# Splitting of queries and keys half a batch behind the projections, and one GpSimd product per tile

## What was changed

The splitting of half n - 1 is put into half n, between its tiles, on all engines; the rotated tiles get a second buffer. The values are projected after the next half's input is turned. GpSimd makes the sine part of a tile with one product over all 512 columns, reading each pair of columns backwards, against sines that are stored with alternating sign. The first half has no splitting, and the last splitting stands behind the loop.

```diff
@@ -69,9 +69,10 @@

 def batches(eng, body):

-    for u in range(2):
-        body(0, u, False)
-    with eng.Fori(1, B - 1) as b:
+    for b in range(2):
+        for u in range(2):
+            body(b, u, False)
+    with eng.Fori(2, B - 1) as b:
         for u in range(2):
             body(b, u, False)
     for u in range(2):
@@ -114,7 +115,7 @@
         m = Scope(nc, ctx, "qkv")
         ident = m.sb("ident", [P, P])
         cos, sin = m.sb("cos", [P, KT, D // 2]), m.sb("sin", [P, KT, D // 2])
-        neg_sin = m.sb("neg_sin", [P, KT, D // 2])
+        both_sin = m.sb("both_sin", [P, KT, D // 2, 2])
         w = m.sb("w", [P, CC, 3 * C])
         b_all = m.sb("b_all", [P, 3 * C])
         xin = [m.sb(f"xin{u}", [P, JT, C]) for u in range(2)]
@@ -122,7 +123,7 @@
         qk = [m.sb(f"qk{i}", [P, QK]) for i in range(2)]
         by_cos = [m.sb(f"by_cos{i}", [P, QK]) for i in range(2)]
         by_sin = [m.sb(f"by_sin{i}", [P, QK]) for i in range(2)]
-        roped = m.sb("roped", [P, JT, QK])
+        roped = [m.sb(f"roped{u}", [P, JT, QK]) for u in range(2)]
         rest = [m.sb(f"rest{i}", [P, HALF]) for i in range(2)]
         parts = [m.sb(f"parts{u}", [P, M, SPLITS, HALF], BF16) for u in range(2)]
         va = [m.sb(f"va{u}", [P, JT, H, 2 * D]) for u in range(2)]
@@ -151,6 +152,10 @@
         block = ctx.enter_context(nc.Block())
         CONSTS = 5

+        def first(b, u):
+
+            return isinstance(b, int) and b == 0 and u == 0
+
         @block.sync
         def _(sp):
             sp.dma_start(ident[:, :], c_ident).then_inc(const_in, 16)
@@ -166,15 +171,20 @@
                 if not last:
                     sp.wait_ge(x_turned, CC * (n + 1))
                     sp.dma_start(xin[u][:, :, :], xs[b + 1, u]).then_inc(x_in[u], 16)
+                if not first(b, u):
+                    store_parts(n - 1, b + u - 1, 1 - u)
+                sp.wait_ge(va_set, n + 1)
+                sp.dma_start(v_aug[b, :, u * JT:(u + 1) * JT, :],
+                             va[u][:, :, :, :].rearrange("p j h d -> p j (h d)")).then_inc(v_out[u], 16)
+
+            def store_parts(n, b, u):
                 sp.wait_ge(third_set, M * (n + 1))
                 for c in range(M):
                     dst = q_parts[c // CC, b, c % CC, :, :, u * HALF:(u + 1) * HALF]
                     sp.dma_start(dst, parts[u][:, c, :, :]).then_inc(parts_out[u], 16)
-                sp.wait_ge(va_set, n + 1)
-                sp.dma_start(v_aug[b, :, u * JT:(u + 1) * JT, :],
-                             va[u][:, :, :, :].rearrange("p j h d -> p j (h d)")).then_inc(v_out[u], 16)

             batches(sp, body)
+            store_parts(2 * B - 1, B - 1, 1)
             for u in range(2):
                 sp.wait_ge(parts_out[u], 16 * M * B)
                 sp.wait_ge(v_out[u], 16 * B)
@@ -206,10 +216,11 @@
                                        start=(c == 0), stop=(c == CC - 1))
                 mm.then_inc(v_made, 1)

-            def turn_roped(n, k):
+            def turn_roped(n, k, u):
+                pe.wait_ge(roped_set, JT * (n + 1))
                 at_least(pe, rest_set, M * n + k - 1)
                 for j in range(JT):
-                    mm = pe.transpose(ps_t[:, k % 2, j * P:(j + 1) * P], roped[:, j, k * P:(k + 1) * P], ident[:, :])
+                    mm = pe.transpose(ps_t[:, k % 2, j * P:(j + 1) * P], roped[u][:, j, k * P:(k + 1) * P], ident[:, :])
                 mm.then_inc(r_turned, 1)

             turn(0, 0)
@@ -219,24 +230,26 @@
                 pe.wait_ge(xT_set, CC * (n + 1))
                 for j in range(JT):
                     queries_keys(n, u, j)
-                values(n, u)
+                    if not first(b, u):
+                        turn_roped(n - 1, j, 1 - u)
                 if not (last and u == 1):
                     turn(b + u, 1 - u)
-                pe.wait_ge(roped_set, JT * (n + 1))
-                for k in range(M):
-                    turn_roped(n, k)
+                values(n, u)

             batches(pe, body)
+            for k in range(M):
+                turn_roped(2 * B - 1, k, 1)

         @block.vector
         def _(dve):
             dve.wait_ge(const_in, 16 * CONSTS)
-            dve.tensor_scalar(neg_sin[:, :, :], sin[:, :, :], -1.0, None, ALU.mult).then_inc(sin_set, 1)
+            dve.tensor_scalar(both_sin[:, :, :, 0], sin[:, :, :], -1.0, None, ALU.mult).then_inc(sin_set, 1)
+            dve.tensor_copy(both_sin[:, :, :, 1], sin[:, :, :]).then_inc(sin_set, 1)
             dve.wait_ge(pads_set, 4)

             def biased(n, u, j):
                 dve.wait_ge(qk_made, JT * n + j + 1)
-                at_least(dve, by_sin_set, 2 * (JT * n + j - 1))
+                at_least(dve, by_sin_set, JT * n + j - 1)
                 at_least(dve, cos_set, JT * n + j - 1)
                 dve.tensor_tensor(qk[j % 2][:, :], ps_qk[:, j % 2, :], b_all[:, 0:QK], ALU.add).then_inc(qk_set, 1)
                 dve.wait_ge(qk_set, JT * n + j + 1)
@@ -246,11 +259,11 @@
                                   qk[j % 2][:, :].rearrange("p (h i two) -> p h i two", i=D // 2, two=2),
                                   tile.unsqueeze(1).unsqueeze(3).to_broadcast([P, 2 * H, D // 2, 2]), ALU.mult).then_inc(cos_set, 1)

-            def rotated(n, j):
-                dve.wait_ge(by_sin_set, 2 * (JT * n + j + 1))
+            def rotated(n, j, u):
+                dve.wait_ge(by_sin_set, JT * n + j + 1)
                 dve.wait_ge(cos_set, JT * n + j + 1)
-                at_least(dve, r_turned, M * n)
-                dve.tensor_tensor(roped[:, j, :], by_cos[j % 2][:, :], by_sin[j % 2][:, :], ALU.add).then_inc(roped_set, 1)
+                at_least(dve, r_turned, M * (n - 1))
+                dve.tensor_tensor(roped[u][:, j, :], by_cos[j % 2][:, :], by_sin[j % 2][:, :], ALU.add).then_inc(roped_set, 1)

             def left(n, k, u):
                 dve.wait_ge(first_set, M * n + k + 1)
@@ -264,16 +277,18 @@
                 for j in range(JT):
                     if j + 1 < JT:
                         biased(n, u, j + 1)
-                    rotated(n, j)
+                    rotated(n, j, u)
+                    if not first(b, u):
+                        left(n - 1, j, 1 - u)
                 dve.wait_ge(v_made, n + 1)
                 at_least(dve, v_out[u], 16 * b)
                 dve.tensor_tensor(va[u][:, :, :, 0:D], ps_v[:, :, :].rearrange("p j (h d) -> p j h d", d=D),
                                   b_all[:, QK:3 * C].rearrange("p (h d) -> p h d", d=D).unsqueeze(1).to_broadcast([P, JT, H, D]),
                                   ALU.add).then_inc(va_set, 1)
-                for k in range(M):
-                    left(n, k, u)

             batches(dve, step)
+            for k in range(M):
+                left(2 * B - 1, k, 1)

         @block.scalar
         def _(act):
@@ -290,8 +305,12 @@

             def body(b, u, last):
                 n = 2 * b + u
+                if not first(b, u):
+                    split(n - 1, b + u - 1, 1 - u)
                 if not (last and u == 1):
                     turned(n + 1, 1 - u)
+
+            def split(n, b, u):
                 at_least(act, parts_out[u], 16 * M * b)
                 for k in range(M):
                     act.wait_ge(r_turned, M * n + k + 1)
@@ -301,6 +320,7 @@
                 second(n, M - 1, u)

             batches(act, body)
+            split(2 * B - 1, B - 1, 1)

         @block.gpsimd
         def _(pool):
@@ -309,17 +329,16 @@
             pool.wait_ge(pads_set, 2)
             for u in range(2):
                 pool.memset(va[u][:, :, :, D:D + 1], 1.0).then_inc(pads_set, 1)
-            pool.wait_ge(sin_set, 1)
+            pool.wait_ge(sin_set, 2)

             def swapped(n, u, j):

                 pool.wait_ge(qk_set, JT * n + j + 1)
                 at_least(pool, roped_set, JT * n + j - 1)
-                pairs = qk[j % 2][:, :].rearrange("p (h i two) -> p h i two", i=D // 2, two=2)
-                out = by_sin[j % 2][:, :].rearrange("p (h i two) -> p h i two", i=D // 2, two=2)
-                for odd, angle in enumerate((neg_sin, sin)):
-                    pool.tensor_tensor(out[:, :, :, odd], pairs[:, :, :, 1 - odd],
-                                       angle[:, u * JT + j, :].unsqueeze(1).to_broadcast([P, 2 * H, D // 2]), ALU.mult).then_inc(by_sin_set, 1)
+                pairs = qk[j % 2][:, :]
+                swapped_pairs = bass.AP(pairs.tensor, pairs.offset + 1, [list(pairs.ap[0]), [D, 2 * H], [2, D // 2], [-1, 2]])
+                pool.tensor_tensor(by_sin[j % 2][:, :].rearrange("p (h i two) -> p h i two", i=D // 2, two=2), swapped_pairs,
+                                   both_sin[:, u * JT + j, :, :].unsqueeze(1).to_broadcast([P, 2 * H, D // 2, 2]), ALU.mult).then_inc(by_sin_set, 1)

             def third(n, k, u):
                 pool.wait_ge(second_set, M * n + k + 1)
@@ -327,13 +346,17 @@

             def body(b, u, last):
                 n = 2 * b + u
```

(13 more changed lines are left out.)

## The computation

```python
def _rope(x):                       # x: (8, 16 heads, 1024, 16)
    ...
    x1, x2 = (xr[..., 0], xr[..., 1])
    rot = jnp.stack((-x2, x1), axis=-1).reshape(x.shape)
    return x * cos + rot * sin
...
qkv = x @ w_attn + b_attn           # x: (8, 1024, 256), w_attn: (256, 768)
q, k, v = jnp.split(qkv, 3, axis=-1)
...
q = _rope(q)
k = _rope(k)
att = jnp.einsum('bhqd,bhkd->bhqk', q, k) * (1.0 / np.sqrt(D))
```

## Baseline

| | before |
|---|---|
| time, median of 3 runs | 3342.66 us (3339.25 to 3344.96) |
| the profiled execution's time | 3342.0 us |
| its span | 3340.6 us |
| busy over the whole span: PE, DVE, ACT, POOL | 74%, 69%, 36%, 52% |
| from 18 to 312 us of the span (first stage), busy PE, DVE, ACT, POOL | 237.8, 218.7, 89.6, 216.0 us |

### Its profile

How to read it: one execution, slowest core, us unless ns; L and a number is a source line. 1 busy time by engine, 2 the same in 40 slices (tenths; PEclk the granted TensorE clock), 3 DMA queues, 4 the chain that set the end, 5 groups by cost and what they waited for, 6 DMA issues and landing times. The chain is left out here.

```text
span 3340.6 us, 47934 instructions
## 1 busy us (share of the span) xinstructions
PE 2486.6 (74%) x13282; PEld 1398.0 (42%) x13304; DVE 2299.3 (69%) x3855; ACT 1197.0 (36%) x2079; POOL 1720.7 (52%) x2154
## 2 busy tenths in 40 slices
PE   7885798989999998768876666666438777489644
PEld 4553343333333333246653433333215554465332
DVE  6775687777777777335652999999978999223535
ACT  2332265556556555635542222222111111241113
POOL 6776133333333333323320699999952777337772
PEclk9897699999999999979997888888658888798777
DMA  4455865656556565122211000000013422785214
GB/s 147 158 182 152 184 98 86 94 87 97 89 92 92 88 94 87 38 86 83 84 60 60 0 26 26 30 32 14 13 36 98 129 79 62 260 311 153 62 53 151
DMA packets 283455, 315.08 MB, mean 94 GB/s; under 512 B 56210, under 2 KB 233991, under 8 KB 280196
## 3 DMA queue, kind: packets, MB, share of 16 engines
q1 hardware_dynamic: 260868, 270.39, 34.5%
q0 software_dynamic: 21248, 33.95, 3.3%
q10 hardware_dynamic: 1152, 8.39, 0.6%
HBM read 213.68 MB, written 122.69 MB: 101 GB/s over the span
## 5 line engine op out<-in xcount | busy, mean ns | idle before, releaser
L736 DVE TENSOR_REDUCE att_neg<-att_ps_ring 128x1 f32<-128x512 f32 (+3 forms) x1216 | 748.1, 656 | 289.6 <-PE att_ps_ring L635 253.2
L702 ACT ACTIVATE att_probs<-att_ps_t 128x1024 f32<-128x1024 f32 (+3 forms) x768 | 583.3, 808 | 454.5 <-PE att_ps_t L652 449.7
L632 PE MATMUL att_ps_ring<-att_K,att_Q 96*128 96x512 bf16 (+3 forms) x1536 | 464.5, 345 | 43.0 <-DMA att_V<-v_aug 41.2
L652 PE MATMUL att_ps_t<-att_Q,att_K 99*128 99x512 bf16 (+3 forms) x1536 | 367.0, 335 | 82.2 <-DMA att_Q<-att_neg_rows 77.2
L666 PE MATMUL att_ps_o<-att_probs,att_V 128*32 128x512 f32 (+3 forms) x3072 | 340.9, 516 | 1.7 <-POOL att_probs L609 0.9
L608 POOL TENSOR_TENSOR att_beat<-att_idle 128x1 f32<-128x1 f32 x512 | 99.7, 195 | 427.1 <-ACT att_probs L702 426.2
L632 PEld LDWEIGHTS att_ps_ring<-att_K,att_Q 96*128 96x128 bf16 x1536 | 148.7, 100 | 364.3 <-DVE att_neg L736 218.7
L1339 PE MATMUL ax_ps_in<-ax_wi,ax_xT 128*128 128x512 f32 (+2 forms) x768 | 272.2, 485 | 17.3 <-ACT ax_xT L1399 11.1
L1263 POOL TENSOR_TENSOR ax_pv<-ax_v,ax_pr 128x2048 f32<-128x2048 f32 x60 | 271.9, 4531 | 1.2 <-POOL ax_pr L1285 0.3
L1470 DVE TENSOR_TENSOR ax_prod<-ax_qkd 128x2048 f32<-128x2048 f32 x64 | 226.5, 3550 | 30.9 <-ACT ax_qkd L1414 29.4
L597 POOL TENSOR_TENSOR att_y_sb<-att_o_sb,att_inv_wide 128x512 f32<-128x512 f32 x64 | 79.7, 1266 | 302.8 <-DMA att_inv_wide<-inv_d 302.8
(11 more groups left out here) (240 smaller groups left out, 4638.3 us busy)
## 6 DMA issues: line engine op xcount, KB each, us to landing
q_parts<-qkv_parts SPq DMA_DIRECT2D x64, 384.0 KB, 3.5
att_Q<-q_parts SPq DMA_DIRECT2D x192, 128.0 KB, 6.2
att_K<-q_parts SPq DMA_DIRECT2D x192, 128.0 KB, 6.8
v_aug<-qkv_va SPq DMA_DIRECT2D x16, 1024.0 KB, 6.6
att_V<-v_aug SPq DMA_DIRECT2D x32, 512.0 KB, 10.1
att_inv_wide<-inv_d SPq DMA_DIRECT2D x32, 512.0 KB
ex_wgu<-fn_expert_gate_up_w_dram SPq DMA_DIRECT2D x64, 256.0 KB, 3.9
qkv_xin<-in_L_attn_x_dram SPq DMA_DIRECT2D x16, 512.0 KB, 6.6
```

The costliest lines, as they stand in the source:

```text
L632: mm = pe.matmul(bank[:, at * w:(at + 1) * w], Q[s.slot][0:KROWS, j, i * P:(i + 1) * P], K[s.slot][0:KROWS, j, HALF * c:HALF * c + w], sta ...
L652: mm = pe.matmul(ps_t[:, hp, x, 0:w], K[s.slot][0:KROWS + SPLITS, j, kt * P:(kt + 1) * P], Q[s.slot][0:KROWS + SPLITS, j, q0:q0 + w], star ...
L702: act.activation(probs[:, a % BUFS, 2 * hp:2 * hp + 2, 0:w], ps_t[:, hp, :, 0:w], ACT.Exp, scale=SCALE).then_inc(exp_done, 1)
L736: dve.tensor_reduce(neg[:, c, :].rearrange("p (j i) -> p j i", i=KT)[:, heads.start:heads.stop, i], bank[:, 0:len(heads) * w].rearrange("p ...
```

## Forecast, written ahead of the run

Only the first stage changes, bound by queue order within and between halves: 13 + 15 x 23.5 + 8 = 374 against 16 x 18.3 = 293, so 81 us more. Predicted 3424 us, range 3385 to 3462.

## Measured

Change in run time: +3.1%.

The changed kernel takes 3445.62 us (median of 4 runs, 3444.67 to 3455.88) against 3343.81 us before (4 runs, 3339.25 to 3345.06): a ratio of 1.0309, 95% interval 1.0292 to 1.0327. It is slower by 102 us, 3.1%.

The account below looks back on a forecast made before the run.

Parts of the forecast that it names:

- The ring over GpSimd: First stage, one tile's way round the queues of VectorE, ScalarE and GpSimd: 4.7 us a tile, three steps 14.1 to 15.
- the hand-overs: Waits between engines within one tile's way round the queues: four of about 0.1 us each.
- The switch between halves: First stage, from ScalarE's last second part through input copies and two projections to the next half's first remainder: 8.9 us.
- a lower clock: TensorE, idle longer in each half, may be granted a slower clock, which would add time; no size given.
- The ends: First half without splitting, about 13 us, and the last splitting hanging behind the first stage, about 8 us.
- The 18.3 us of a half before: A half batch's time in the unchanged first stage, from its first and last stores: (311.9 - 35.8 - 2)/15.
- The product: GpSimd's two products of a tile, 0.73 us each, become one, estimated at 1.15 us.
- The other way: If the queues overlap after all: about 16 us per half from VectorE's 12 us and the input switch, near 3310 us.

## Afterwards

### Why the prediction was right, and where its sizes were off

**The main cause.** The change spreads the splitting of one half among the tiles of the next, and the order it gives the queues closes two chains in series. In the first, each tile's sum on VectorE waits for GpSimd's product, which stands in GpSimd's queue behind the third part of the block before, which waits for the remainder that VectorE made a step earlier. In the second, ScalarE copies the next half's input only after its last part of the splitting, so that TensorE waits 4.2 to 6.1 us before each half. A half batch takes 24.83 us instead of 18.27. With only GpSimd's order changed, the product ahead of the third part, the kernel took 3369.29 us (1.0092 of before); with only ScalarE's copies moved ahead of the last second part, 3370.35 us (1.0098); with both, 3321.94 us (0.9949, 95% interval 0.9935 to 0.9963), against 3445.62 us (1.0309) of the change as it was made. The orders are the loss; the same change, with these two put right, is a gain of 18 us.

**The ring over GpSimd.** For the way of one tile round the queues (remainder, second part, third part, product, sum) the prediction gave 4.7 us and up to 0.3 more where VectorE's cosine holds up the third part, 14.1 to 15 us for three steps. The trace shows 4.89, 4.89 and 4.44 us, 14.2 in all. The third part is held up in two of the three steps, 1.60 us instead of 1.16, and the product takes 1.26 us instead of 1.15; against that, the five instructions alone come to 4.86 us, so that the hand-overs, for which the prediction had 0.4 us, add 0.03. So the path is as forecast, and its length came out near because two small errors cancelled.

**The switch between halves.** For the way from a half's last remainder by ScalarE's copies and TensorE's first two projections to the next half's first remainder, the prediction added up 8.9 us. The half shown has 11.6 us, and the mean is 24.83 - 14.2 = 10.6. This is the term that was too small, and the excess is TensorE's: the prediction had the first projection at 1.78, the four transposes behind it at 0.6 and the second projection at 1.78 us, 4.2 in all; in the half shown they take 7.2 us (223.90 to 231.13), with the first projection at 3.78 us (3.20 to 3.78 in all 14 halves), the transposes at 1.06 and the second projection at 2.77. TensorE's granted clock is 0.50 there, from 223.90 to 228.33 us: the lower of its two levels, 1.2 and not 2.4 GHz, after a wait of 4.4 us (some 6 us in four halves). The prediction said that a lower clock would add, and gave no number for it. In the kernel with GpSimd's order changed, a half at a granted clock of 1.00 took 18.44 us and one at 0.92 took 20.18 us with the other engines' work the same: 1.74 us. That the clock makes up all of the 1.7 us missing in the mean is argued from this, and no run shows it by itself. The Trainium skill says in "TensorE: Matmul & The Clock Gate", section "What's actually happening", that the lower clock is the default and that activity releases it; the trace agrees, since with the input copied early TensorE waits 1.62 us, its granted clock in the first projection is 1.00, and the projection takes 1.98 us.

**The ends.** The prediction took 13 us for the first half and 8 us for the splitting behind the last. The last stores come 6.3 us after those before them. The stage is 94.7 us longer, where the prediction summed 81: 15 halves at 24.83 instead of 23.5 us add 20 us, and the shorter ends take 6 back, by the difference of the two. So the forecast of 3424 us was 22 us short, 14 in the stage and 8 behind it, and a part of the miss in the halves was hidden by the ends, which is luck. The 18.3 us of a half before was read with a small slip: 0.57 us is the length of one of a half's four stores and not their distance, which is 0.66 us (309.92 to 311.9 us); the 2 us taken off for them is right.

**The product.** The prediction saw in the one product a small saving of GpSimd's time inside the ring. By itself, in the kernel before, it cost 9 us (3348.80 against 3339.77 us, ratio 1.0033, interval 1.0016 to 1.0050): VectorE's sum waits for the whole product, and its mean goes from 1.09 to 1.48 us. What it costs or saves inside the changed kernel was not run.

**The other way.** The prediction put 3310 us and about 16 us per half as what would come if the ring overlapped after all. With both orders changed it is 3321.94 us and 16.58 us per half, so that estimate of what the interleaving could give was near; the change as made does not reach it. How the 16 us was made up (12 us of VectorE's work and the switch of inputs) is not what was measured: three steps of the ring take 8.8 us and the switch 7.8.

**Left open.** Some 8 us of the longer span lie behind the first stage, in unchanged code, whose length differs between traces of kernels that share it by up to 17 us. Two smaller parts of the change, the values projected behind the turning of the next input and the second buffer of the rotated tiles, were not run by themselves.

### What to carry to other kernels

When work of one step is put between the work of another, write down for each engine what stands ahead of what in its queue, and follow a result through all the queues until it comes back to the first: here VectorE, ScalarE, GpSimd, VectorE, 4.9 us for a step (233.06 to 237.95 us) in which no engine was busy more than 2.9. Issue what depends on nothing recent, such as a product or the next input's copy, ahead of what waits for the result just made; the same instructions then took 124 us less. A copy that lets TensorE start earlier pays twice if TensorE would otherwise begin at its lower clock.

### What the runs showed of the hardware that was not expected

- Halves of one kernel, the changed one with each product ahead of the third part, differed by 1.74 us with the same instructions (18.44 against 20.18 us), with 2.0 to 2.1 us of TensorE's idle time before the first projection in both; only the granted clock (1.00 against 0.92) and TensorE's own times differed.
- Joining two GpSimd products of 0.73 us into one of 1.26 us (timed where nothing held it up) made the kernel before slower by 0.33%: VectorE's sum waits for a whole instruction (1.76 us in it), while two short ones let it in between (1.23 us).
